# Inverse deviations spread by TensorE products for two of eight groups, with the order around them changed

### What does this kernel compute?

```python
h = concat(emb_table[ids], interp(|stft(one_hot(ids))|) @ proj_w.T + proj_b)   # token table + 33 spectral frames
n = layernorm(h)
Q, K, V = n @ Wq + bq, n @ Wk + bk, n @ Wv + bv
h = h + softmax(Q . K over the keys within 2 positions, / sqrt(256)) V
n = layernorm(h)
p, i = top_2(softmax(n @ router_w + router_b))        # 8 experts, capacity 1280 rows each
h = h + sum over the two experts of  p * (gelu(n @ w1 + b1) @ w2 + b2)
```

### What was edited?

For groups 0 and 1 the inverses are spread by a product on TensorE of a broadcast column of the identity (`ident`) with `rinv`, into two PSUM banks, and VectorE multiplies from there. Groups 2 to 7 still go by DRAM, two groups earlier in the queue of the DMA issuer. On TensorE, VectorE and ScalarE the work of group 0 is put ahead of the second half of the sums and of part of the weight blocks. Five more weight blocks (11 to 15) have their low part made by VectorE and not by GpSimd, and these need one ScalarE operation each instead of two. Some tiles lie elsewhere in on-chip memory.

```diff
-LOW_ON_DVE = (0, 1, 2)
+LOW_ON_DVE = (0, 1, 2, 11, 12, 13, 14, 15)
+BY_PRODUCT = 2
...
@@ the DMA issuer
             send_inverse(0)
-            spread_inverse(0)
-            spread_inverse(1)
+            spread_inverse(2)
+            spread_inverse(3)
             fill(0)
+            fill(2)
             send_inverse(1)
-            spread_inverse(2)
-            fill(2)
-            spread_inverse(3)
             fill(4)
+            spread_inverse(4)
+            fill(6)
+            sp.dma_start(out[NT:NT + ST, :, :].rearrange("t p c -> (t p) c").rearrange(
+                "(p t) c -> p t c", p=P), x2w[:, 0:ST, 0:H]).then_inc(filled, 16)
+            spread_inverse(5)
             for g in range(NG):
-                if 4 <= g + 3 < NG:
-                    spread_inverse(g + 3)
-                if g == 0:
-                    fill(6)
-                    sp.dma_start(out[NT:NT + ST, :, :].rearrange("t p c -> (t p) c").rearrange(
-                        "(p t) c -> p t c", p=P), x2w[:, 0:ST, 0:H]).then_inc(filled, 16)
                 send_residual(g)
+                if g + 6 < NG:
+                    spread_inverse(g + 6)
@@ ScalarE
-            for n in range(7, 13):
-                pair_high(n)
+            pair_high(7)
...
-                if g == 0:
-                    wait_weights(act)
+                if g <= 2:
+                    stages_of_rows(g)
...
+                if g < 2:
+                    pair_high(14 + g)
...
             copy_g(0)
+            for n in range(8, 11):
+                pair_high(n)
             deviations(1)
             nc.scalar.activation(warm[:, 1:2], epsr[:, :], ACT.Exp)
-            copy_ut(0)
             for t in range(TPG):
                 exps(0, t)
-            pair_high(13)
+            copy_ut(0)
+            pair_high(11)
             copy_prT(0)
             copy_g(1)
-            pair_high(14)
-            pair_high(15)
+            pair_high(12)
+            pair_high(13)
             for g in range(NG):
                 attend(g)
@@ VectorE
+            def normed_by_product(g):
+                for hf, spread in enumerate((bank[2], bank[5])):
+                    cols = slice(hf * HW, (hf + 1) * HW)
+                    dve.wait_ge(spread_done, 2 * g + hf + 1)
+                    nc.vector.tensor_tensor(u[0:KZ - 1, g, cols], zall[0:KZ - 1, g, cols], spread[0:KZ - 1, 0:HW],
+                                            ALU.mult).then_inc((u_half, u_ready)[hf], 1)
...
+                nc.vector.tensor_copy(uE[:, g, :].rearrange("k (t c) -> k t c", c=KEX),
+                                      firsts(u[:, g, :])).then_inc(uE_ready, 1)
...
-            times_z(4)
-            times_z(5)
...
+                if g < 2:
+                    pair_low(14 + g)
...
-            normed(0)
+            normed_by_product(0)
+            times_z(4)
+            times_z(5)
             times_z(6)
-            times_z(7)
+            normed_by_product(1)
             dve.wait_ge(ld_mask, 16)
             scores(0)
+            times_z(7)
+            invert(1)
+            probs(0)
             dve.wait_ge(v_done, 1)
             centre(tb, bank[2][0:KZ, :].rearrange("p (b c) -> p b c", b=B), 2, v_chain, tb_centred)
-            probs(0)
-            normed(1)
             last_keys(0)
+            pair_low(11)
...
-            invert(1)
+            pair_low(12)
+            pair_low(13)
             for g in range(NG - 1):
                 attend(g)
@@ TensorE
+            def spread_product(g):
+                pe.wait_ge(rinv_ready, 1)
+                wait(pe, u_ready, g)
+                for hf, spread in enumerate((bank[2], bank[5])):
+                    for n in range(2):
+                        row = g * SEGS + 2 * hf + n
+                        last = mm(spread[0:KZ - 1, n * SEG:(n + 1) * SEG],
+                                  ident[0:SEG_ROWS, row:row + 1].to_broadcast([SEG_ROWS, KZ - 1]), rinv,
+                                  start=True, stop=True)
+                    last.then_inc(spread_done, 1)
+            spread_product(0)
             mz(4)
-            mz(5)
             pe.wait_ge(qk_ready, 2)
...
             last.then_inc(b_done, 1)
-            sums(4)
-            mz(6)
-            sums(5)
-            mz(7)
+            mz(5)
...
             table_times_u(0)
+            mz(6)
+            sums(4)
+            spread_product(1)
+            scores(0)
+            sums(5)
+            mz(7)
             sums(6)
             sums(7)
-            scores(0)
+            turn_u(0)
+            table_times_u(1)
             values()
-            turn_u(0)
             turn_probs(0)
+            turn_values()
+            mix(0)
             router_tables()
-            table_times_u(1)
             for g in range(NG):
                 attend(g)
```

More of the change, by code:

```diff
@@ L191, in build @@
         pr = work(P, [TPG, KEYS])
-        zm, zm_odd = (carve(reg_a, used - k * TPG * KEYS, KZ, [2, HW]) for k in (1, 2))
+        zm = carve(reg_a, used - TPG * KEYS, KZ, [2, HW])
         prT = work(P, [GRP])
         prE = work(TPG * KEX, [TPG, 32])
+        zm_odd = carve(reg_a, used, KZ, [2, HW])
         ut = work(P, [TPG, KZ])
@@ L208, in build @@
         assert used <= 8960
-        qT, kT = (carve(reg_a, 4 * TPG * KEYS + k, P, [2, B, KZ]) for k in (2 * WIN, WIN))
+        qT = carve(reg_a, 4 * TPG * KEYS + 2 * WIN, P, [2, B, KZ])
+        kT = carve(reg_a, 4 * TPG * KEYS + 2 * WIN + GRP + 2 * TPG * KEYS, P, [2, B, KZ])
         cut = 0
@@ L289, in build @@
             "u_ready", "g_done", "g_ready", "s_done", "masked"))
+        spread_done, u_half = sem("spread_done"), sem("u_half")
         exp_done, rec_ready, probs_ready, ut_done, ut_ready, pt_done = (sem(n) for n in (
@@ L398, in _ @@
             sp.dma_start(mask, masks).then_inc(ld_mask, 16)
-            sp.dma_start(inv_std[KZ - 1:KZ, :, :], frames_of[FR:FR + 1, 0:2, :]).then_inc(one_landed, 16)
+            for row in (u, inv_std):
+                sp.dma_start(row[KZ - 1:KZ, :, :], frames_of[FR:FR + 1, 0:2, :]).then_inc(one_landed, 16)
             for n in range(STAGES, 2 * E):
@@ L410, in spread_inverse @@
             def spread_inverse(g):
-                wait(sp, u_ready, g - 1)
-                wait(sp, inv_landed, 32 * g)
+                if g >= BY_PRODUCT + 2:
+                    sp.wait_ge(u_ready, g - 1)
+                wait(sp, inv_landed, 32 * (g - BY_PRODUCT))
                 src = inv_dram[g:g + 1, :]
@@ L678, in attend, with stages_of_rows @@
                         rows_high(c, chunk_tiles(c)[3:6])
+            def stages_of_rows(g):
+                act.wait_ge(stage_free, pool_lows(2 * E))
+                act.wait_ge(stage_free_v, LOW_ON_DVE.index(13 + g) + 1)
             copy_g(0)
+            for n in range(8, 11):
+                pair_high(n)
             deviations(1)
             nc.scalar.activation(warm[:, 1:2], epsr[:, :], ACT.Exp)
-            copy_ut(0)
             for t in range(TPG):
                 exps(0, t)
-            pair_high(13)
+            copy_ut(0)
+            pair_high(11)
             copy_prT(0)
             copy_g(1)
-            pair_high(14)
-            pair_high(15)
+            pair_high(12)
+            pair_high(13)
             for g in range(NG):
@@ L775, in _, with pair_low @@
             nc.vector.tensor_copy(x2i[:, 0:ST, H], con[:, C_PAD:C_PAD + ST]).then_inc(fill_ready, 1)
-            for n in LOW_ON_DVE:
+            def pair_low(n):
                 dst = (w1s, w2s)[n % 2]
@@ L782, in _ @@
                                                ALU.mult, ALU.subtract).then_inc(stage_free_v, 1)
+            for n in range(3):
+                pair_low(n)
             dve.wait_ge(ld_pw, 32)
@@ L824, in invert @@
                 wait(dve, rows_sent, 16 * half)
+                wait(dve, spread_done, 2 * BY_PRODUCT * half)
                 nc.vector.reciprocal(rinv, sd).then_inc(rinv_ready, 1)
@@ L844, in normed @@
                 wait(dve, ut_done, g - 1)
-                dve.wait_ge(one_landed, 16)
-                dve.wait_ge(inv_landed, 32 * (g + 1))
+                dve.wait_ge(inv_landed, 32 * (g - BY_PRODUCT + 1))
                 nc.vector.tensor_tensor(uE[:, g % 2, :].rearrange("k (t c) -> k t c", c=KEX),
@@ L849, in normed @@
                 nc.vector.tensor_tensor(u[:, g % 2, :], zall[:, g, :], inv_std[:, g % 2, :], ALU.mult).then_inc(u_ready, 1)
+            def normed_by_product(g):
[4 more added lines that the diff above has]
+                                            ALU.mult).then_inc((u_half, u_ready)[hf], 1)
+                dve.wait_ge(one_landed, 32)
+                dve.wait_ge(u_half, g + 1)
+                dve.wait_ge(u_ready, g + 1)
+                nc.vector.tensor_copy(uE[:, g, :].rearrange("k (t c) -> k t c", c=KEX),
+                                      firsts(u[:, g, :])).then_inc(uE_ready, 1)
             def scores(g):
@@ L1201, in values @@
             def values():
-                pe.wait_ge(sd_ready, 1)
```

(17 more changed lines are left out.)

### What does the profiler show before the change?

One profiled execution on the slowest core, in us unless ns is written; L12 is line 12 of the kernel. 1 busy time (PEld: TensorE's weight loads), 2 busy tenths in 40 slices (PEclk: granted clock), 3 DMA queues, 4 the chain that ended last, 5 costly groups with the idle time before them and its releaser, 6 DMA issues.

```text
span 435.6 us, 7116 instructions
## 1 busy us (share of the span) xinstructions
PE 344.7 (79%) x2511; PEld 265.6 (61%) x2511; DVE 263.1 (60%) x804; ACT 213.2 (49%) x463; POOL 227.5 (52%) x166
## 2 busy tenths in 40 slices
PE   2789669996863956400699999999999999999980
PEld 2657347774632734200378888888888888888860
DVE  6943242486964666863366676766666666676740
ACT  2555954575844643540145554555554555554530
POOL 4052923000672672566755566655757656476662
PEclk9999685796985895555699999999999999999995
DMA  6999703993351340264979568777667787564442
GB/s 176 315 369 346 278 17 155 415 395 96 120 175 46 137 154 26 89 213 151 237 148 144 75 93 112 113 112 103 92 86 114 112 108 119 83 87 51 50 56 28
DMA packets 83623, 63.12 MB, mean 145 GB/s; under 512 B 56248, under 2 KB 77017, under 8 KB 82146
## 3 DMA queue, kind: packets, MB, share of 16 engines
q1 hardware_dynamic: 68996, 43.26, 35.5%
q0 software_dynamic: 14592, 19.41, 25.9%
HBM read 16.10 MB, written 36.06 MB: 120 GB/s over the span
## 4 chain that ended last, share of the span: by engine, by line
PE 59%; DVE 13%; ACT 8%; issue 6%; another core or an unknown queue 4%; DMA 3%; POOL 2%; SPq 2%; ACTq 0%; DVEq 0%; POOLq 0%
PE bank L1384 23%; PE bank L1396 23%; ACT reg_h L544 2%; PE bank L1157 2%; DVE reg_z L1037 2%; ACT reg_a L601 1%; POOL out L522 1%; PE bank L1262 1%; DMA reg_a<-inv_rows 1%; SPq L420 1%; ACT reg_p L627 1%; PE bank L1303 1%; DVE reg_a L749 1%; PE bank L1271 1%
## 5 line engine op out<-in xcount | busy, mean ns | idle before, releaser
L522 POOL DMA_INDIRECT out<-reg_h,meta x80 | 128.6, 1608 | 79.4 <-DVE reg_h L1128 59.3
L1384 PE MATMUL bank<-reg_z,w1s 128*128 128x320 f16 x768 | 119.0, 303 | 17.5 <-DMA reg_z<-slot_rows 17.5
L1396 PE MATMUL bank<-w2s,reg_h 128*128 128x256 f16 x960 | 117.6, 273 | 1.7 <-DVE reg_h L1121 1.3
L498 POOL DMA_INDIRECT slot_rows<-reg_z,slots x64 | 66.0, 1031 | 76.1 <-DVE slots L1022 53.1
L1396 PEld LDWEIGHTS bank<-w2s,reg_h 128*128 128x128 f16 x960 | 93.7, 98 | 17.4 <-DVE reg_h L1121 2.1
L1384 PEld LDWEIGHTS bank<-reg_z,w1s 128*128 128x128 f16 x768 | 75.9, 99 | 43.8 <-issue 17.5
L706 ACT ACTIVATE reg_a<-bank,b1s 128x320 f32<-128x320 f32 x128 | 67.4, 527 | 63.2 <-PE bank L1384 59.7
L1119 DVE TENSOR_SCALAR reg_h<-reg_a 128x320 f16<-128x320 f32 x128 | 44.3, 346 | 44.5 <-ACT reg_a L706 41.7
L717 ACT ACTIVATE reg_h<-bank,meta 128x256 f32<-128x256 f32 x80 | 37.8, 473 | 63.1 <-PE bank L1396 44.2
L1121 DVE SCALAR_TENSOR_TENSOR reg_h<-reg_a,reg_h 128x320 f16<-128x320 f32 x128 | 63.1, 493 | 4.4
L1128 DVE SCALAR_TENSOR_TENSOR reg_h<-reg_p,meta,reg_h 128x256 f32<-128x256 f32 x80 | 38.8, 485 | 31.8 <-ACT reg_h L717 30.5
(11 more groups left out here) (175 smaller groups left out, 381.1 us busy)
## 6 DMA issues: line engine op xcount, KB each, us to landing
slot_rows<-reg_z SPq DMA_DIRECT2D x8, 1360.0 KB, 9.4
reg_h<-w SPq DMA_DIRECT2D x12, 512.0 KB, 8.7
out<-reg_p SPq DMA_DIRECT2D x8, 512.0 KB
reg_w<-w SPq DMA_DIRECT2D x4, 512.0 KB, 9.9
reg_a<-inv_rows SPq DMA_DIRECT2D x8, 193.5 KB
out<-reg_z SPq DMA_DIRECT2D x1, 1280.0 KB, 17.9
out<-reg_h,meta POOLq DMA_INDIRECT x80
reg_a<-masks SPq DMA_DIRECT2D x1, 1056.0 KB, 10.3
```

The costliest lines, as they stand in the source:

```text
L498: nc.gpsimd.indirect_dma_start(out=slot_rows, out_offset=bass.IndirectOffsetOnAxis(ap=slots[:, side, n:n + 1], axis=0), in_=x2w[:, n % RIN ...
L522: nc.gpsimd.indirect_dma_start(out=out.rearrange("t p c -> (t p) c"), out_offset=bass.IndirectOffsetOnAxis(ap=meta[:, k, s, 0:1], axis=0), ...
L1384: last = mm(bank[n % 4][:, 0:CH], w1s[:, wp, e, kt, f * P:(f + 1) * P], xT[:, k % XB, 2 * xp + kt, c * CH:(c + 1) * CH], start=(kt == 0 an ...
L1396: last = mm(bank[4 + n % 4][:, 0:H], hT[:, k % 2, hp, f, s * P:(s + 1) * P], w2s[:, wp, e, f, :], start=(f == 0 and hp == 0 and wp == 0), ...
```

### How fast was the old version?

| what | before |
|---|---|
| time, median of 3 runs (lowest to highest) | 442.46 us (437.19 to 444.35) |
| the profiled execution: time / span | 437.42 us / 435.6 us |
| TensorE matmul busy | 344.7 us (79%) |
| VectorE busy | 263.1 us (60%) |
| ScalarE busy | 213.2 us (49%) |
| GpSimd busy | 227.5 us (52%) |
| TensorE's granted clock, mean of the span | 0.871 of full speed |

### What happened to the run time?

New time over old: 0.9647, so faster.

The changed kernel took 424.53 us (median of 10 executions, 420.87 to 430.34) beside 442.98 us of the kernel before (436.81 to 452.88): ratio 0.9647, 95% interval 0.9590 to 0.9704. It is faster by 3.5%. The profiled execution took 420.44 us, its span is 418.5 us (before 435.6 us).

What follows compares the result with a forecast made beforehand. The prediction took short steps of TensorE, VectorE and ScalarE waiting for each other before the experts' layers to hold back the rest. Its terms, 10 + 2.5 - 1, about 12 us gained, gave 430.5 us, range 422 to 439 us.

Steps and rivals of the forecast that it cites:

- an earlier start of the groups: Before the experts' layers: whatever starts the groups earlier moves the whole rest; about 12 us gained in sum.
- The round trip is replaced by about 2 us, so some 8 us of it go: Between group 0's first inverse and the multiplication needing it spread: the product replaces the DMA's trip, saving some 8 us.
- The residual of group 0 at about 65 us: 10 us gained: At the end of group 0's chain: the residual starts at about 65 us, not 75.40 us, gaining 10 us.
- 2.5 us, the wait for the inverses of group 4, goes: On VectorE: the wait for group 4's inverses, now fetched earlier, goes, gaining a further 2.5 us.
- Two weight splits inside groups 0 and 1 cost perhaps 1 us: On VectorE: two of the weight splits moved there fall inside groups 0 and 1, costing perhaps 1 us.
- The unnamed wait I leave as it is: On VectorE: a wait of 8.16 us whose releaser the trace does not name was left as it is.
- The case for a slower kernel: The unnamed wait, a held-up transfer, doubles and TensorE's chain stays slow: about 446 us; no chance of its own given.

### Why was the prediction right, and where it was off?

The prediction was 430.5 us in a range of 422 to 439 us, faster by over 2% the likeliest; 424.53 us was measured, 3.5% faster. The path that it named, an earlier start of the groups, is the one that gave the gain. That the time fell into the range owes something to the range's width: of the 13.7 us by which the first group's residual starts sooner, 6.5 us come from TensorE's clock, which is in none of its terms.

**The main cause.** In the new order everything of group 0 up to its residual is one close chain on TensorE, and it gains fully only if the inverses arrive early, while TensorE is still at work on other things. With VectorE's use of the product held back until the first transfer from DRAM had landed, and all else as in the change, the kernel took 438.61 us beside 438.52 us of the kernel before and 419.95 us of the change: the whole gain was gone. Of these 18.7 us 9.2 came back when TensorE was merely kept busy with useless products through the wait, so about half of the gain is TensorE's clock and half the earlier arrival itself. The early arrival needs the order as well: with the product alone put into the kernel before, it took 442.88 us, ratio 1.0068, because ScalarE copied the table's product only after its weight blocks, at 53.98 us. Product and order together, without the low parts moved to VectorE, gave a ratio of 0.9662, beside 0.9647 of the whole change.

**"The round trip is replaced by about 2 us, so some 8 us of it go": right.** The 2 us stood on no row; from the end of the inverse to the multiplication it was 2.2 us, before 10.1 us. VectorE's multiplication started 7.9 us sooner, the scores of group 0 8.2 us sooner (45.22 us, not 53.42 us). The scores owe it to the order as well: with the product alone they started at 54.62 us, since ScalarE's copy held them.

**"The residual of group 0 at about 65 us: 10 us gained": the step that was mis-sized.** It started at 61.72 us, 13.7 us sooner. The prediction let the chain behind the scores (value table, turning, mix, router's tables) "remain", with no shorter products in it, and said that this chain would not gain all of the 8 us; which term makes 10 of the 8 it does not say. The lengths in the old trace were in good part those of a lowered clock. In the kernel before, the clock was 0.80 of full speed from 35 to 54 us and 0.66 from 54 to 75.4 us; in the change, where TensorE is busy for 25.7 of 26.7 us, it was 1.00 and 0.94, and the mix took 1.04 us, not 1.92 us, the scores 1.15 us, not 2.13 us. That the clock does this, and not the waiting alone, two kernels show that start the chain equally late, at 47.4 and 47.5 us: with the product held back and TensorE idle for 6.39 us the residual came 30.9 us later and the kernel took 438.61 us, with 24 useless products on TensorE in the waiting time 20.4 us later and 429.38 us. After the idle wait the granted clock was 0.50, the lower level (1.2 of 2.4 GHz), for 21 us on end, although TensorE was busy all the while; after the useless products it was 0.97 on the mean up to the residual. The Trainium skill, in "TensorE: Matmul & The Clock Gate", section "HAM oscillation — how this bites in real kernels", describes such waits of TensorE for a transfer, after which the next burst of products starts at half rate. The trace agrees: after the idle time the table's product took 2.02 us, after the useless products 1.10 us.

**"2.5 us, the wait for the inverses of group 4, goes": right.** It is no longer there (0 us ahead of the operation at 83.90 us). From group 0's residual to the end of the first routing the time fell by 3.1 us, and VectorE's rows split it: the routing steps around this wait took 5.99 us before and 3.36 us after, so 2.6 us are the wait; 1.7 us came in the residual of group 0, at the higher clock (its products took 6.2 us before, 4.4 us after); and 1.1 us were lost to a weight split.

**"Two weight splits inside groups 0 and 1 cost perhaps 1 us": right.** The first (68.49 us) fell into idle time of VectorE, which still waited 1.88 us for TensorE behind it. The second (77.29 us, 1.20 us long) stands in VectorE's chain of the first routing: the step around it took 1.34 us, before 0.21 us, so it cost 1.1 us. The moved low parts as a whole were small: alone in the kernel before they gave 0.6% (ratio 0.9936), and without them the change had a ratio of 0.9662, which can't be told from the 0.9647 with them.

**"The unnamed wait I leave as it is": right as far as can be told.** This is a wait of VectorE of 8.16 us, in the groups' later part, whose releaser the trace does not name. From the first slots to the experts' layers it took 98.8 us before and 98.2 us after, and this stretch varies by 7 us between profiles; the wait was 8.16 us and is 6.09 us. The prediction's guess of its cause was a transfer held up. The traces add a coincidence, no more: four of ScalarE's six unnamed waits in the two traces end (135.96 and 165.00 us before, 118.32 and 149.48 us after) 2.8 to 3.1 us after GpSimd starts the last of a run of scatters to the experts' slots. No run tested it. The case for a slower kernel, that this wait doubles and TensorE stays slow, did not come; but its second half names what happened where the product was held back until the transfer had landed: TensorE's part of the chain stayed slow and the gain was eaten.

### What carries over to other kernels?

A transfer that a chain of small products waits for costs its own length and then, if TensorE idles meanwhile, a slower clock for what follows: here 6.4 us of idle time, where the operand came late, cost 9 us more than the same wait with TensorE kept busy. Before costing a change that closes such a gap, read the granted clock of the stretch and price the products behind it at the lengths that rows at the full clock show. And a shorter path to one operand is worth nothing until the other engines' queues let its consumer go ahead: look, for each copy in the chain, at what stands before it on its own engine, and change both together.

### What did the runs show of the hardware that was not expected?

In several rows a tiny operation of VectorE lasted as long as a whole operation of GpSimd beside it. The timeline of the kernel with product and order, but the low parts on GpSimd:

```profile
83.17 0.17 DVE L938 SCALAR_TENSOR_TENSOR gap<-gap 128x8 f32<-128x8 f32 x1
...
83.34 2.13 POOL L489 TENSOR_TENSOR w2s<-reg_h,w2s 128x1024 f16<-128x1024 f32 x1 [7.55 <-ACT w2s L551]
83.37 2.12 DVE L940 TENSOR_TENSOR var<-var,gap 128x8 f32<-128x8 f32 x1
```

The sum of 128 x 8 elements took 2.12 us where its neighbour of the same size took 0.17 us, and it ended 0.02 us after GpSimd's operation. The Trainium skill, in "GPSIMD Engine Reference", section "1. Specifications", has GpSimd share its on-chip memory interfaces with VectorE, with contention for instructions of VectorE that run in a mode of two ports or have two inputs there. The row agrees for this one, which has two inputs.

A copy with one input did the same, and on the chain that holds the first group: in that kernel VectorE's copy of 98 x 2 elements at 56.16 us took 2.12 us, up to 0.03 us after the end of GpSimd's operation, and 0.16 us in the change, where GpSimd has no such operation at that time; TensorE waited 2.96 us for it. Whether it ran in a mode of two ports no row shows. The change has such a case too, for which TensorE did not have to wait: a copy of 98 x 16 elements took 1.90 us at 45.87 us beside GpSimd and 0.17 us at 39.47 us. What these cases are worth in the kernel's time was not measured.

Useless products kept the clock up: 24 products of constants, 5.34 us of otherwise idle TensorE time, were worth 9.2 us in the kernel whose operand came late. In the kernel before, 14 such products in each of two waits gave no clear gain (440.72 us, ratio 0.9916, interval 0.9801 to 1.0030). There the first filling ended 4.40 us before the operand came; after this wait the first product still took 1.16 us, but the sixteen sums behind it 3.62 us, beside 1.98 us at the full clock.
